# Three small TensorE jobs of the last tile moved into the second layer of the tile before it, and the last transposes moved between two parts of a projection

## The chip, the cores and the metric

The kernel runs on one core of a Trainium2 chip, as one launch. The metric is the device time of one execution in microseconds; three timed runs of the kernel before have a median of 997.88 us (997.44 to 998.05). The profile is of a further execution of 996.12 us, whose span from the first to the last instruction is 994.1 us.

## What is computed

Input x is 4 x 1024 rows of 512 values. Each row is normalised (mean and variance), and the normalised rows xn go through two branches whose results are added to x:

```
x  = L0_attn_x
xn = layernorm(x)
x  = x + attn(xn) + ffn(xn)

attn: q, k, v = xn@Wq, xn@Wk, xn@Wv ; rotary on q and k ; 16 heads of 32
      per chunk of 128 rows: intra = ((q k^T) * dmask) v ; inter = (q * q_decay) kv ; kv carried on
      a = intra + inter ;  a = a * rsqrt(mean(a^2) + 1e-5) * rms_w ;  return a @ Wo
ffn:  W_syn and W_out made ternary (-1, 0, 1 times the mean of their absolute values)
      z = xn @ W_syn^T + b_syn            (2048 values a row)
      thresh = the 204th largest of the row ; hidden = relu(z) where z >= thresh, else 0
      return layernorm(xn + hidden @ W_out^T + b_out) * gamma + beta
```

## The kernel before

The 4096 rows are 32 tiles of 128 rows, T0 to T31. Every engine has its own instruction stream, written out by hand: a prologue (weights), 31 steps of a software pipeline over the tiles, and `last_steps`, a list of what is left of T29, T30 and T31. Streams meet only through semaphores; `wait(engine, name, tile, ...)` stands in front of the instruction that needs it. There is no scheduler: the order in the code is the order on the engine. The change touches only `last_steps` of TensorE (PE) and VectorE (DVE) and the helpers that they call.

What the last steps are made of, by the names of the code:

- `network_high(T30)` and `network_low(T30)`: the second layer of the feed-forward branch of T30, 16 + 16 matmuls of 128x512 into the PSUM bank `p_ffn` (the hidden values are split into a high and a low fp16 half). The high half waits for a DMA transpose (`hiT`), the low half for another (`loT`).
- `squares_summed(T31)`: one matmul with a column of ones, which gives the sum of squares of each attention row of T31 (the squares were added up by GpSimd, POOL). `mean_square` on DVE reads it out of PSUM into `veR`; POOL raises it to -1/2 (`root_of_squares`); `factors` on DVE cuts the root into a power of two and a mantissa; ScalarE (ACT) makes a diagonal matrix of the powers (`diagonal`); `factors_spread` on PE spreads it over all partitions by one matmul; `attention_normalised` on DVE multiplies the attention rows by it; ACT rounds them to a high half (`attention_high`), POOL makes the low half (`attention_low`), and `attention_projected` on PE multiplies them with Wo: 12 matmuls of 128x512 into `p_wo`, the first eight with the high half, the last four with the low half.
- `segments(T31, k)`: 16 maxima of eight over segments of 128 values of a row, in four lots of four. `selection(T31)`: the 32 largest of those by four rounds of a maximum of eight and a replacement (lines 1485 and 1488), a pick of the threshold among them (line 1492, called `sel` below), and a flag for rows in which the threshold can't be trusted (`fail`). `last_failures` on PE sums the flag over the rows, `flags` and `threshold` on DVE read the sum and take the general way only if it is not zero.
- `last_hidden(q)`: DVE sets the values of a quarter of T31's row below the threshold to zero. `last_flipped(q)`: four PE transposes of 128x128 of that quarter into PSUM; `last_high` (ACT) and `last_low` (DVE) take the two halves out; `last_network` multiplies them with W_out.
- `network_out`, `out_stats`, `out_moments`, `out_root`, `out_shift`, `out_normalised`, `out_scaled`, `out_added`, `store`: the closing normalisation of a tile and its way out. T31's `network_out` waits until `out_added` of T30 has read the buffer `y`.

On PE the order of these is: second layer of T30 with the sum of squares between its halves, `factors_spread`, `last_failures`, `attention_projected`, then the four quarters. On DVE `mean_square(T31)` stands between the third and the fourth lot of `segments`, and `factors(T31)` between the last lot and `selection`.

Of the kernel before, what the change touches and what calls it, by code (L numbers as in the profile page):

```python
# [30 lines left out]
NB = N // P  # L31
# [19 lines left out]
def build(nc, x, Wq, Wk, Wv, Wo, rms_w, W_syn, b_syn, W_out, b_out, gamma, beta,  # L51
          t_rot, t_dmask, t_qdec, t_kdec, t_rc, t_keep, t_ident, t_iota, out):
    ctx = ExitStack()
    with ctx:
# [749 lines left out]
        def _(pe):  # L804
# [182 lines left out]
                wait(pe, "diag_ready", u, 1, 1)  # L987
                nc.tensor.matmul(p_wo[:, P:2 * P], ones16, diag, start=True, stop=True).then_inc(S["factors_spread"], 1)

            def network_high(d):  # L990

                wait(pe, "hiT", d, 16, 16)
                wait(pe, "y_ready", d, 1, 0)
                if d.n == 0:
                    for q in range(4):
                        pe.wait_ge(S[f"outT{q}"], 16)
                for k in range(NB):
                    nc.tensor.matmul(p_ffn, hT[:, k, :], woutT[:, k, :], start=k == 0, stop=False)  # L998

            def network_low(d):  # L1000

                wait(pe, "loT", d, 16, 16)
                for k in range(NB):
                    last = nc.tensor.matmul(p_ffn, hT[:, NB + k, :], woutT[:, k, :], start=False, stop=k == NB - 1)  # L1004
                last.then_inc(S["ffn_done"], 1)

            def attention_projected(u):

                wait(pe, "ah_ready", u, 1, 1)
                if u.n == 0:  # L1010
                    pe.wait_ge(S["wo_low"], 1)
                terms = [(l, w, g) for l, w in ((0, 0), (0, 1), (1, 0)) for g in range(HG)]
                for m, (l, w, g) in enumerate(terms):
                    if l and g == 0:
                        wait(pe, "al_ready", u, 1, 1)
                    last = nc.tensor.matmul(p_wo, ahl[:, l, g, :], wo[:, w, g, :], start=m == 0, stop=m == len(terms) - 1)  # L1016
                last.then_inc(S["wo_done"], 1)
# [53 lines left out]
            def last_failures():  # L1071

                wait(pe, "fail_ready", T31, 1, 1)
                wait(pe, "veR_ready", T31, 1, 1)
                nc.tensor.matmul(sbank[0][0:1, 1:2], fail, ones[:, 0:1], start=True, stop=True).then_inc(S["fail_all"], 1)

            def last_flipped(q):

                pe.wait_ge(S["hq_ready"], q + 1)
                wait(pe, "z_out", T31, 4, 4)  # L1080
                wait(pe, "P_ready", T31, 4, 4)
                for k in range(4):
                    last = nc.tensor.transpose(h_flips[q][:, k * P:(k + 1) * P],
                                               z[:, 1, (4 * q + k) * P:(4 * q + k + 1) * P], ident)
                last.then_inc(S["hq_flip"], 1)
# [11 lines left out]

            def last_steps():
                network_high(T29)
                failures(T30)  # L1100
                network_low(T29)
                q_transposed(T31)
                factors_spread(T30)
                scores(T31, 0)
                scores(T31, 1)
                scores(T31, 2)
                earlier_values(T31)
                attention_projected(T30)
                scores(T31, 3)
                values(T31, 0)  # L1110
                values(T31, 1)
                values(T31, 2)
                values(T31, 3)
                network_high(T30)
                squares_summed(T31)
                network_low(T30)
                wait(pe, "att_added", T31, 1, 0)
                factors_spread(T31)
                last_failures()
                attention_projected(T31)  # L1120

                last_flipped(0)
                last_flipped(1)
                last_network(0, "hq_high")
                last_network(0, "hq_low")
                last_network(1, "hq_high")
                last_flipped(2)
                last_network(1, "hq_low")
                last_flipped(3)
                last_network(2, "hq_high")  # L1130
                last_network(2, "hq_low")
                last_network(3, "hq_high")
                last_network(3, "hq_low")
# [7 lines left out]
        def _(dve):  # L1141
# [332 lines left out]
                nc.vector.scalar_tensor_tensor(masked, z[:, t.par, :], t2, z[:, t.par, :], ALU.is_le,  # L1474
                                               ALU.mult).then_inc(S["w_out"], 1)

            def selection(t):

                wait(dve, "sum3", t, 1, 1)
                nc.vector.tensor_scalar(rank, s3, -0.5, TOPK - N / 2, ALU.mult, ALU.add).then_inc(S["top_step"], 1)  # L1480
                wait(dve, "seg_done", t, 16, 16)
                nc.vector.tensor_reduce(m8, cand[:, 0, :].rearrange("p (s k) -> p s k", k=8)[:, :, 7], AX.X,
                                        ALU.max).then_inc(S["top_step"], 1)
                for r in range(RANKS // 8):
                    nc.vector.max(top[:, 8 * r:8 * r + 8], cand[:, r % 2, :]).then_inc(S["top_step"], 1)  # L1485
                    if r < RANKS // 8 - 1:
                        wait(dve, "top_step", t, 12, 3 + 2 * r)
                        nc.vector.match_replace(cand[:, (r + 1) % 2, :], top[:, 8 * r:8 * r + 8], cand[:, r % 2, :],  # L1488
                                                -BIG).then_inc(S["top_step"], 1)
                        wait(dve, "top_step", t, 12, 4 + 2 * r)  # L1490
                wait(dve, "top_step", t, 12, 9)
                nc.vector.scalar_tensor_tensor(sel, iota, rank, top, ALU.is_equal, ALU.mult,  # L1492
                                               accum_out=val).then_inc(S["top_step"], 1)
                wait(dve, "top_step", t, 12, 10)

                nc.vector.tensor_scalar(pre, val, 0.0, None, ALU.is_le).then_inc(S["top_step"], 1)
                nc.vector.tensor_scalar(s1, m8, val, None, ALU.is_gt).then_inc(S["top_step"], 1)
                wait(dve, "top_step", t, 12, 12)
                nc.vector.tensor_scalar(fail, pre, s1, None, ALU.max).then_inc(S["fail_ready"], 1)
# [81 lines left out]
            def last_steps():  # L1581
                z_chunk(T31, 3)
                flags(T30, p_wo[0:1, 0:1])
                state_moved(T30)
                mean_square(T30)
                threshold(T30)
                next_guess(T30)
                factors(T30)
                hidden(T30, z[:, 0, :])
                wait(dve, "guess_ready", T31, 1, 1)  # L1590
                nc.vector.tensor_scalar(pre, nt0, off, None, ALU.subtract).then_inc(S["nt_step"], 1)
                first_step(T31)
                q_decayed(T31)
                network_out(T29)
                attention_normalised(T30)
                second_step(T31)
                below(T31)
                probs(T31, 0)
                probs(T31, 1)
                out_stats(T29)  # L1600
                out_moments(T29)
                probs(T31, 2)
                probs(T31, 3)
                segments(T31, 0)
                segments(T31, 1)
                attention_added(T30)
                out_shift(T29)
                segments(T31, 2)
                mean_square(T31)
                segments(T31, 3)  # L1610
                factors(T31)
                selection(T31)

                attention_normalised(T31)
                flags(T31, sbank[0][0:1, 1:2])
                threshold(T31)
                last_hidden(0)
                network_out(T30)
                last_hidden(1)
                last_low(0)  # L1620
                last_hidden(2)
                last_low(1)
                last_hidden(3)
                out_stats(T30)
                out_moments(T30)
                last_low(2)
                out_shift(T30)
                last_low(3)
                attention_added(T31)

                network_out(T31)
                out_stats(T31)
                out_moments(T31)
                wait(dve, "yst", T31, 4, 3)
                nc.vector.scalar_tensor_tensor(y, y, mvD[:, 0:1], gam, ALU.subtract, ALU.mult).then_inc(S["t_ready"], 1)
                dve.wait_ge(S["t_ready"], 1)
                wait(dve, "rD_ready", T31, 1, 1)
                wait(dve, "out_stored", T31, 16, 0)
                wait(dve, "att_added", T31, 1, 1)
                nc.vector.scalar_tensor_tensor(o, y, rD, slot(xr, T31), ALU.mult, ALU.add).then_inc(S["out_ready"], 1)  # L1640
# [60 lines left out]
```

## Time and profile before

| what | value |
|---|---|
| timed runs, median (lowest to highest) | 997.88 us (997.44 to 998.05) |
| profiled execution | 996.12 us |
| its span | 994.1 us |
| mean granted TensorE clock | 0.982 |
| busy, share of the span | PE 94%, DVE 83%, POOL 73%, ACT 59%, PE weight loads 49% |
| chain that ended last, by engine | PE 77%, DVE 12%, issue 4%, DMA 3%, POOL 2% |

The span and the busy shares are of the profiled execution; what lies around the span is the rest of its 996.12 us. A busy share is an average over 31 alike steps and the stretches at both ends, so it says little on the last 30 us, which are read from the timeline of each engine and the chain of waits there.

### The profile page before, as it was taken

What the parts mean: (1) busy time and instruction counts of PE and PEld (TensorE: products, weight loads), DVE (VectorE), ACT (ScalarE), POOL (GpSimd) and SP (SyncE); (2) the same over time, 40 slices, a digit from 0 to 9 for tenths busy, and PEclk for the clock granted to TensorE, in tenths of its full rate; (3) what the DMA queues carried; (4) which work ended last, traced back from release to release, by engine and by line L of the source; (5) the groups of instructions that cost most, each with busy time, mean ns of one, the idle gap of its engine ahead of it and who ended that gap; (6) DMA issues with size and microseconds to landing.
All of it is one profiled execution on the core that took longest, in us unless ns stands there. A gap on an engine that the chain in (4) does not pass through costs nothing.

```text
span 994.1 us, 19271 instructions
## 1 busy us (share of the span) xinstructions
PE 932.7 (94%) x6771; PEld 484.8 (49%) x6771; DVE 827.5 (83%) x2294; ACT 583.9 (59%) x777; POOL 727.8 (73%) x653
## 2 busy tenths in 40 slices
PE   5856999999999999999999999999999999999976
PEld 2433455554555555554555555545555545455533
DVE  6888888888888888888888888888888888888876
ACT  6869456566555565665555665655565665555641
POOL 1844688686887886887877868696886868788543
PEclk9978999999999999999999999999999999999989
DMA  9866644654565456556554654654455547554450
GB/s 323 215 232 128 117 88 85 116 110 94 117 109 100 83 92 118 99 104 117 100 98 85 102 117 93 110 117 97 91 86 112 112 92 118 104 103 82 76 96 32
DMA packets 322371, 111.08 MB, mean 112 GB/s; under 512 B 308448, under 2 KB 308704, under 8 KB 321504
## 3 DMA queue, kind: packets, MB, share of 16 engines
q1 hardware_dynamic: 318432, 102.42, 52.7%
q10 hardware_dynamic: 3840, 7.41, 2.1%
q8 instruction: 54, 0.88, 0.4%
q14 instruction: 45, 0.37, 0.1%
HBM read 24.34 MB, written 8.39 MB: 33 GB/s over the span
## 4 chain that ended last, share of the span: by engine, by line
PE 77%; DVE 12%; issue 4%; DMA 3%; POOL 2%; ACT 0%; SPq 0%; ACTq 0%; DVEq 0%; POOLq 0%
PE proj L890 42%; PE p_ffn L1004 10%; PE p_wo L1016 8%; PE p_ffn L998 5%; PE p_av L962 3%; PE sbank L953 3%; PE p_av L973 3%; DVE top L1485 2%; DVE cand L1488 2%; DVE sel L1492 2%; DVE cand L1374 2%; DMA area<-in_L_ffn_W_syn_dram 1%; PE sbank L898 1%; DMA area<-in_L_attn_Wk_dram 1%; PE sbank L1058 1%
## 5 line engine op out<-in xcount | busy, mean ns | idle before, releaser
L890 PE MATMUL proj<-wqkv,xT 128*128 128x512 f16 x1152 | 261.0, 384 | 2.3 <-DVE area L1267 2.2
L890 PE MATMUL proj<-wsynT,xT 128*128 128x512 f16 x1024 | 240.6, 384 | 0.0
L890 PEld LDWEIGHTS proj<-wqkv,xT 128*128 128x128 f16 x1152 | 112.1, 99 | 130.7 <-issue 8.6
L890 PEld LDWEIGHTS proj<-wsynT,xT 128*128 128x128 f16 x1024 | 95.5, 98 | 101.7 <-issue 3.3
L1267 DVE SCALAR_TENSOR_TENSOR area<-proj,c,gb 128x512 f32<-128x512 f32 x128 | 95.5, 746 | 55.8 <-PE proj L890 55.8
L717 POOL TENSOR_TENSOR hl<-area,hl 128x2048 f16<-128x2048 f32 x31 | 127.0, 4098 | 5.9 <-ACT hl L534 5.9
L998 PE MATMUL p_ffn<-woutT,area 128*128 128x512 f16 x496 | 113.7, 383 | 2.7 <-DMA area<-hl 2.7
L448 ACT ACTIVATE area<-area 128x1024 f16<-128x1024 f32 x64 | 64.1, 1048 | 83.2 <-POOL area L671 83.2
L1004 PE MATMUL p_ffn<-woutT,area 128*128 128x512 f16 x496 | 112.4, 380 | 0.0
L1374 DVE MAX8 cand<-area 128x8 f32<-128x128 f32 x512 | 108.0, 278 | 1.1
L722 POOL TENSOR_TENSOR ahl<-pair_a,ahl 128x512 f16<-128x512 f32 x32 | 37.0, 1158 | 90.4 <-DVE area L1474 87.8
L1474 DVE SCALAR_TENSOR_TENSOR area<-area,c 128x2048 f32<-128x2048 f32 x32 | 75.3, 2352 | 29.1 <-POOL hl L717 29.0
L1016 PE MATMUL p_wo<-wo,ahl 128*128 128x512 f16 x384 | 90.0, 384 | 1.6 <-ACT ahl L411 1.1
L506 ACT ACTIVATE diag<-ident,c 128x128 bf16<-128x128 f32 x32 | 12.8, 401 | 128.5 <-DVE c L1355 128.5
L539 ACT ACTIVATE pair_b<-pair_b,c 128x512 f32<-128x512 f32 x31 | 25.2, 813 | 99.6 <-DVE c L1468 99.6
L637 POOL TENSOR_TENSOR c<-c 128x1 f32<-128x1 f32 x32 | 18.6, 582 | 83.4 <-DVE c L1257 83.4
L1426 DVE SCALAR_TENSOR_TENSOR area<-area,c 128x2048 f32<-128x2048 f32 x31 | 78.7, 2539 | 0.0
L998 PEld LDWEIGHTS p_ffn<-woutT,area 128*128 128x128 f16 x496 | 49.0, 103 | 55.5 <-DMA area<-hl 3.0
L676 POOL TENSOR_TENSOR area<-area 128x512 f16<-128x512 f32 x64 | 73.6, 1171 | 2.4 <-ACT area L448 2.4
L1004 PEld LDWEIGHTS p_ffn<-woutT,area 128*128 128x128 f16 x496 | 46.1, 98 | 52.3
L515 ACT ACTIVATE Pr<-area,c 128x2048 f16<-128x2048 f32 x32 | 63.6, 1988 | 8.2 <-DVE c L1311 8.2
L534 ACT ACTIVATE hl<-area 128x2048 f16<-128x2048 f32 x31 | 59.2, 1910 | 11.3 <-DVE area L1426 11.3
(232 smaller groups left out, 1822.6 us busy)
## 6 DMA issues: line engine op xcount, KB each, us to landing
xrn<-in_L_attn_x_dram SPq DMA_DIRECT2D x32, 256.0 KB, 3.0
out_dram<-pair_b SPq DMA_DIRECT2D x32, 256.0 KB, 2.1
woutT<-in_L_ffn_W_syn_dram ACTq DMA_DIRECT2D x2, 1024.0 KB, 11.1
area<-in_L_ffn_W_syn_dram ACTq DMA_DIRECT2D x2, 1024.0 KB, 11.9
woutT<-in_L_ffn_W_out_dram SPq DMA_DIRECT2D x2, 1024.0 KB, 11.5
area<-in_L_attn_Wq_dram ACTq DMA_DIRECT2D x1, 1024.0 KB, 6.8
area<-in_L_attn_Wk_dram ACTq DMA_DIRECT2D x1, 1024.0 KB, 9.6
area<-in_L_attn_Wv_dram ACTq DMA_DIRECT2D x1, 1024.0 KB, 11.8
```

Of the source, the lines that this page charges most:

```text
L448: nc.scalar.activation(qks[:, m, :, 0:2 + m:1 + m, :], src.unsqueeze(2).to_broadcast([P, H, 2, DH]), ACT.Copy).then_inc(S["qk_hi"], 1)
L515: nc.scalar.activation(unused, z[:, t.par, :], ACT.Sign, bias=nt0, accum_out=s1).then_inc(S["sum1"], 1)
L676: nc.gpsimd.tensor_tensor(qks[:, m, :, 2 - m, :], qk[:, b.par, m * E:(m + 1) * E].rearrange("p (h d) -> p h d", h=H), qks[:, m, :, 0, :], ...
L717: nc.gpsimd.tensor_tensor(hl[:, 1, :], src, hl[:, 0, :], ALU.subtract).then_inc(S["lo_ready"], 1)
L890: last = nc.tensor.matmul(bank, xT[:, b.par, k, :], w, start=m == 0, stop=m == len(pairs) - 1)
L998: nc.tensor.matmul(p_ffn, hT[:, k, :], woutT[:, k, :], start=k == 0, stop=False)
L1004: last = nc.tensor.matmul(p_ffn, hT[:, NB + k, :], woutT[:, k, :], start=False, stop=k == NB - 1)
L1016: last = nc.tensor.matmul(p_wo, ahl[:, l, g, :], wo[:, w, g, :], start=m == 0, stop=m == len(terms) - 1)
L1267: nc.vector.scalar_tensor_tensor(z[:, b.par, n * 512:(n + 1) * 512], proj[(b.par + 3 + n) % 2], gs, gb[:, n * 512:(n + 1) * 512], ALU.mult ...
L1374: nc.vector.max(cand[:, 0, 8 * n:8 * n + 8], masked[:, n * SEG:(n + 1) * SEG]).then_inc(S["seg_done"], 1)
L1426: nc.vector.scalar_tensor_tensor(dst, z[:, u.par, :], thr, z[:, u.par, :], ALU.is_ge, ALU.mult).then_inc(S["h_ready"], 1)
L1474: nc.vector.scalar_tensor_tensor(masked, z[:, t.par, :], t2, z[:, t.par, :], ALU.is_le, ALU.mult).then_inc(S["w_out"], 1)
```

## The change

Four edits, all in the last steps:

1. `squares_summed(T31)` is issued in the middle of `network_high(T30)` (after 8 of its 16 matmuls) instead of behind it.
2. `last_failures` and `factors_spread(T31)` are issued in the middle of `network_low(T30)`, instead of behind it and in the other order.
3. `last_flipped(0)` is issued inside `attention_projected(T31)`, between its eight matmuls with the high half and its four with the low half, instead of behind it.
4. On DVE all four lots of `segments(T31)` and the first two rounds of `selection(T31)` come ahead of `mean_square(T31)`, and `factors(T31)` comes behind `selection`, instead of ahead of it.

No instruction is added or removed; ACT, POOL and SP keep their order.

```diff
-            def network_high(d):
+            def network_high(d, halfway=None):
...
                 for k in range(NB):
+                    if k == NB // 2 and halfway:
+                        halfway()
                     nc.tensor.matmul(p_ffn, hT[:, k, :], woutT[:, k, :], start=k == 0, stop=False)
...
-            def network_low(d):
+            def network_low(d, halfway=None):
...
                 for k in range(NB):
+                    if k == NB // 2 and halfway:
+                        halfway()
                     last = nc.tensor.matmul(p_ffn, hT[:, NB + k, :], woutT[:, k, :], start=False, stop=k == NB - 1)
...
-            def attention_projected(u):
+            def attention_projected(u, between=None):
...
                 for m, (l, w, g) in enumerate(terms):
+                    if l and g == 0 and between:
+                        between()
                     if l and g == 0:
                         wait(pe, "al_ready", u, 1, 1)
...
+            def last_sums():
+                last_failures()
+                wait(pe, "att_added", T31, 1, 0)
+                factors_spread(T31)
...
-                network_high(T30)
-                squares_summed(T31)
-                network_low(T30)
-                wait(pe, "att_added", T31, 1, 0)
-                factors_spread(T31)
-                last_failures()
-                attention_projected(T31)
-
-                last_flipped(0)
+                network_high(T30, lambda: squares_summed(T31))
+                network_low(T30, last_sums)
+                attention_projected(T31, lambda: last_flipped(0))
+
                 last_flipped(1)
...
-            def selection(t):
+            def selection(t, between=None):
...
                 for r in range(RANKS // 8):
+                    if r == 2 and between:
+                        between()
                     nc.vector.max(top[:, 8 * r:8 * r + 8], cand[:, r % 2, :]).then_inc(S["top_step"], 1)
...
                 segments(T31, 2)
-                mean_square(T31)
                 segments(T31, 3)
+                selection(T31, lambda: mean_square(T31))
                 factors(T31)
-                selection(T31)
```

How the instructions stand in PE's stream in the last steps, first before. `p_ffn` is the bank of T30's second layer, `sbank0<-ones,pair_a` the sum of squares, `p_wo<-diag` the spread of the factors, `sbank0<-ones,c` the sum of the flag, `p_wo<-wo,ahl` the last projection, `proj0<-ident` the transposes of the first quarter; a line's number is that of its own kernel.

```order
L998 MATMUL p_ffn<-woutT,area1 128x512 [waits y_ready,hiT]
L998 MATMUL p_ffn<-woutT,area1 128x512 x15
L1023 MATMUL sbank0<-ones,pair_a 128x1 [waits P_ready,sq_sum]
L1004 MATMUL p_ffn<-woutT,area1 128x512 [waits loT]
L1004 MATMUL p_ffn<-woutT,area1 128x512 x15
L988 MATMUL p_wo<-diag,ones16 128x128 [waits diag_ready,att_added]
L1075 MATMUL sbank0<-ones,c 1x1 [waits veR_ready,fail_ready]
L1016 MATMUL p_wo<-wo,ahl 128x512 [waits ah_ready]
L1016 MATMUL p_wo<-wo,ahl 128x512 x7
L1016 MATMUL p_wo<-wo,ahl 128x512 [waits al_ready]
L1016 MATMUL p_wo<-wo,ahl 128x512 x3
L1083 MATMUL proj0<-ident,area1 128x128 [waits P_ready,z_out,hq_ready]
```

The same place of PE's stream now:

```order
L1000 MATMUL p_ffn<-woutT,area1 128x512 x7
L1029 MATMUL sbank0<-ones,pair_a 128x1 [waits P_ready,sq_sum]
L1000 MATMUL p_ffn<-woutT,area1 128x512 x8
L1008 MATMUL p_ffn<-woutT,area1 128x512 [waits loT]
L1008 MATMUL p_ffn<-woutT,area1 128x512 x7
L1081 MATMUL sbank0<-ones,c 1x1 [waits veR_ready,fail_ready]
L988 MATMUL p_wo<-diag,ones16 128x128 [waits diag_ready,att_added]
L1008 MATMUL p_ffn<-woutT,area1 128x512 x8
L1022 MATMUL p_wo<-wo,ahl 128x512 [waits ah_ready]
L1022 MATMUL p_wo<-wo,ahl 128x512 x7
L1094 MATMUL proj0<-ident,area1 128x128 [waits P_ready,z_out,hq_ready]
L1022 MATMUL p_wo<-wo,ahl 128x512 [waits al_ready]
```

The sum of squares has moved up by eight matmuls, the flag's sum and the spread by eight, and four transposes (the first stands here) have moved ahead of the projection's last four matmuls.

DVE's stream from the last lot but one of T31's maxima on, before. `cand<-area1` are the maxima of the segments, `c<-sbank0` is `mean_square`, the line that waits for `rstdR_ready` the first of `factors`, `top` the rounds of `selection`.

```order
L1374 MAX cand<-area1 128x8 x3
L1391 TENSOR_SCALAR c<-sbank0 128x1 [waits ss_done]
L1374 MAX cand<-area1 128x8 [waits top_step,w_out]
L1374 MAX cand<-area1 128x8 x3
L1355 TENSOR_SCALAR c<-c 128x1 [waits diag_ready,rstdR_ready]
L1357 TENSOR_SCALAR c<-c 128x1
L1360 TENSOR_SCALAR c<-c 128x1 [waits factor_step]
L1480 TENSOR_SCALAR c<-c 128x1 [waits sum3]
L1482 TENSOR_REDUCE c<-cand 128x1 [waits seg_done]
L1485 MAX top<-cand 128x8
```

The end of `selection` and what follows it on DVE now (the two rounds ahead of these rows are the ones that have moved ahead of `mean_square`):

```order
L1496 MATCH_REPLACE cand<-top,cand 128x128 [waits top_step]
L1397 TENSOR_SCALAR c<-sbank0 128x1 [waits ss_done,top_step]
L1493 MAX top<-cand 128x8
L1496 MATCH_REPLACE cand<-top,cand 128x128 [waits top_step]
L1493 MAX top<-cand 128x8 [waits top_step]
L1500 SCALAR_TENSOR_TENSOR sel,c<-iota,c,top 128x32 [waits top_step]
L1504 TENSOR_SCALAR c<-c 128x1 [waits top_step]
L1505 TENSOR_SCALAR c<-c 128x1
L1507 TENSOR_SCALAR c<-c 128x1 [waits top_step]
L1361 TENSOR_SCALAR c<-c 128x1 [waits diag_ready,rstdR_ready]
L1363 TENSOR_SCALAR c<-c 128x1
L1366 TENSOR_SCALAR c<-c 128x1 [waits factor_step]
```

Behind the wait for the sum of squares DVE now has two rounds, the pick, the flag and then the factors; before, it had four maxima, the factors and the whole of `selection`.

## Rows read from the trace of the kernel before

**Rows 1.** The page, its first line.

```profile
span 994.1 us, 19271 instructions
```

**Rows 2.** Chain that ended last, 957 to 994 us: start us, us, what.

```profile
964.20 5.32 PE p_ffn L998 x16
...
974.25 0.69 DVE pair_a L1367
...
978.88 0.60 ACT area L600
...
988.18 0.76 DVE pair_b L1452
```

**Rows 3.** Timeline of PE, 964 to 988 us: start, us, engine, line, op, [idle before].

```profile
969.35 0.28 PE L1023 MATMUL sbank<-ones,pair_a 128*128 128x1 f32 x2
969.49 3.61 PE L1004 MATMUL p_ffn<-woutT,area 128*128 128x512 f16 x16
972.94 0.22 PE L988 MATMUL p_wo<-diag,ones 128*128 128x128 bf16 x1
974.38 0.19 PE L1075 MATMUL sbank<-ones,c 128*1 128x1 f32 x2 [1.23 <-DVE c L1499]
975.64 2.76 PE L1016 MATMUL p_wo<-wo,ahl 128*128 128x512 f16 x12 [1.07 <-ACT ahl L411]
978.24 1.16 PE L1083 MATMUL proj<-ident,area 128*128 128x128 f32 x8
979.53 2.76 PE L1093 MATMUL p_ffn<-woutT,area 128*128 128x512 f16 x12
...
983.43 0.60 PE L1083 MATMUL sbank<-ident,area 128*128 128x128 f32 x4
983.87 3.62 PE L1093 MATMUL p_ffn<-woutT,area 128*128 128x512 f16 x16
```

**Rows 4.** Timeline of PE in an earlier step, around a spread of factors.

```profile
924.38 0.22 PE L988 MATMUL p_wo<-diag,ones 128*128 128x128 bf16 x1
924.44 2.75 PE L890 MATMUL proj<-wqkv,xT 128*128 128x512 f16 x12
```

**Rows 5.** Timeline of VectorE: one pick of an earlier step, and the last steps.

```profile
944.93 1.15 DVE L1492 SCALAR_TENSOR_TENSOR sel<-iota,c,top 128x32 f32<-128x32 f32 x1
...
969.66 0.16 DVE L1391 TENSOR_SCALAR c<-sbank 128x1 f32<-128x1 f32 x1 [5.11 <-PE sbank L1023]
...
972.47 0.29 DVE L1485 MAX8 top<-cand 128x8 f32<-128x128 f32 x1
...
973.51 0.25 DVE L1492 SCALAR_TENSOR_TENSOR sel<-iota,c,top 128x32 f32<-128x32 f32 x1
...
974.12 0.21 DVE L1499 TENSOR_SCALAR c<-c 128x1 f32<-128x1 f32 x1
...
976.19 1.18 DVE L1572 SCALAR_TENSOR_TENSOR area<-area,c 128x512 f32<-128x512 f32 x1
```

**Rows 6.** Line 1492 over the span: ns min/median/max, first and last start.

```profile
L1492 DVE SCALAR_TENSOR_TENSOR sel<-iota,c,top x32: 252/716/1210, 85.0 to 973.5; 128x32 f32<-128x32 f32 x32
```

**Rows 7.** Timeline of GpSimd in the last steps.

```profile
964.29 0.46 POOL L733 TENSOR_TENSOR pair_a<-pair_a 128x128 f32<-128x128 f32 x1
969.90 0.55 POOL L711 TENSOR_TENSOR c<-c 128x1 f32<-128x1 f32 x1 [5.15 <-DVE c L1391]
970.42 1.27 POOL L738 TENSOR_TENSOR pair_b<-pair_b,gam 128x512 f32<-128x512 f32 x1
...
975.67 1.15 POOL L722 TENSOR_TENSOR ahl<-pair_a,ahl 128x512 f16<-128x512 f32 x1 [2.64 <-ACT ahl L411]
```

**Rows 8.** Timeline of ScalarE, the diagonal of T31.

```profile
970.70 0.40 ACT L506 ACTIVATE diag<-ident,c 128x128 bf16<-128x128 f32 x1 [6.08 <-DVE c L1355]
```

**Rows 9.** Stretches: busy us of PE, PEld, DVE, ACT, POOL; granted clock, DMA, GB/s.

```profile
966.00:967.00 1.00, 1.00 (x3) 0.29 (x2) 0.00 (x0) 0.00 (x0) 0.00 (x0) 0.50 0.84 154
...
974.00:975.00 1.00, 0.19 (x2) 0.09 (x2) 0.94 (x4) 0.04 (x1) 0.00 (x0) 1.00 0.59 221
```

## The prediction

> **What bounds the kernel now.** I read the page first. Its time is one execution's span, 994.1 us [rows 1], of a profiled time of 996.12 us, so 2.0 us lie around the span; the median of the timed runs is 997.88 us, 1.8 us above the profiled execution. The sum is made on the profiled one and carried over as a difference.
>
> Only the last steps change, so the second view is the chain of waits at the end, and there the reader is to see which engine hands to which. The second layer of T30 starts at 964.20, when its transposed hidden values have landed [rows 2]. From there PE is the thread: the chain leaves it for DVE after the sum of squares, comes back through `attention_normalised` at 974.25, and leaves PE again for ACT's copy of the first transposes at 978.88 [rows 2]. The third view, PE's timeline, shows what that costs. PE has three holes: 1.23 us before the flag's sum at 974.38, 1.07 us before the last projection at 975.64 [rows 3], and a short one before the first quarter's layer at 979.53, worked out below. From 979.53 on it has none: 12 matmuls, transposes at 983.43, sixteen more to 983.87 + 3.62 = 987.49 [rows 3]. The kernel's last output then starts at 988.18 [rows 2], when T30's own output chain releases the buffer; that chain hangs on ACT behind the fourth quarter's transposes (983.43), so it moves with PE.
>
> A full matmul costs PE (972.94 - 969.49) / 16 = 0.2156 us [rows 3]. The first layer half took 969.35 - 964.20 = 5.15 us for sixteen [rows 2, 3] against 3.45 for the second: 1.70 us were lost because the granted clock was 0.50, the 1.2 GHz level [rows 9], after PE had stood idle for the transposed values.
>
> **The change, part by part.**
>
> *Sum of squares in mid-layer.* Its input is ready: POOL's last addition ends at 964.29 + 0.46 = 964.75 [rows 7]. Eight matmuls at half clock end at 964.20 + 8 x 0.431 = 967.65. There it costs PE what it cost before, 969.49 - 969.35 = 0.14 us [rows 3]; if the clock is still low, at most twice that, so the low half starts at 969.49 to 969.63. From its start to DVE's reading took 969.66 - 969.35 = 0.31 [rows 3, 5], at half clock 0.62 at most: DVE reads it at 967.96 to 968.27 instead of 969.66. I take the early end, as the clock was to rise about there.
>
> *DVE behind that wait.* Before, DVE stood 5.11 us in front of `mean_square` [rows 5]; four maxima and two rounds now fill that. What is left is two rounds, the pick and the flag. With 0.16 for `mean_square`, the third round starts at 968.12. From the third round to the pick: 973.51 - 972.47 = 1.04 [rows 5], so 969.16. Here a new collision comes in. POOL takes the root 969.90 - 969.66 = 0.24 after `mean_square`, and at 0.76 after it multiplies T29's output for 1.27 us [rows 5, 7]: now 968.72 to 969.99, right over the pick. The pick takes 0.25 us in the last step but 1.15 in the step before [rows 5]; over the kernel its 32 rows lie between 252 and 1210 ns [rows 6], so in many steps something holds it. The Trainium skill (SBUF — State Buffer, "SBUF: two separate sides") says that a DVE operation with two SBUF inputs and a GpSimd operation lock each other out for a whole instruction; the pick has two, the maxima one. The spread of the pick's rows agrees with it. I therefore let the pick end just behind POOL, at 970.04, where a free one would end at 969.41: 0.63 lost. The factors follow 974.25 - 973.76 = 0.49 after the pick's end [rows 2, 5]: 970.53. ACT starts the diagonal within the 0.21 us of such a small operation [rows 5] and takes 0.40 [rows 8]: ready at 971.14, at the late end 971.45.
>
> *Flag and spread in mid-layer.* The middle of the low half is 969.49 + 8 x 0.2156 = 971.21. The flag's sum (two tiny passes, which I price like the sum of squares, 0.14) puts the spread at 971.35; the diagonal is there 0.21 earlier (late case: 971.49 against 971.45). So PE should not stall, but this is tight. Behind a spread in mid-stream the next matmul followed after 0.06 [rows 4]; its result is there after 0.22. The low half goes on at 971.41 and leaves PE free at 971.41 + 8 x 0.2156 = 973.13.
>
> *Last projection.* The normalisation starts at about 971.60; the projection could start 975.64 - 974.25 = 1.39 behind that [rows 2, 3], at 972.99. PE is free at 973.13, so PE decides: 975.64 - 973.13 = 2.51 us won. This is also where both big holes go: there is enough layer left behind the spread to hide normalisation and rounding.
>
> *First transposes inside the projection.* They start at 973.13 + 8 x 0.2156 = 974.85. DVE must have cut the first quarter: before, 976.19 - 974.25 = 1.94 behind the normalisation, 1.18 us long, with POOL's low half starting at 975.67 beside it [rows 5, 7]. All three move together, so 973.54 + 1.18 = 974.72, 0.13 in time. Four transposes cost 983.87 - 983.43 = 0.44 [rows 3]; the four last matmuls 0.86; the second four transposes start at 976.15 and end their turn at 976.59. (DVE needs T30's output, 0.76 [rows 2], and the second quarter before them, about 1.5 in all: 976.22, so up to 0.07 late.) ACT copies the first quarter 978.88 - 978.24 = 0.64 behind the transposes' start, for 0.60 [rows 2, 3]: done at 976.09, in time. The quarter's layer starts at 976.59 instead of 979.53. Before, projection and eight transposes would have let it start at 975.64 + 12 x 0.2156 + 0.88 = 979.11: the third hole was 0.42.
>
> **Sum:** 2.51 + 0.42 = 2.93 us, less up to 0.07; I take 2.9. All behind 979.53 moves as a block, since PE has no hole there and the output chain hangs on its transposes. ACT and POOL do the same work in the same order. The profiled execution would come to 996.12 - 2.9 = 993.2, and the timed median to 997.88 - 2.9 = 995.0 us.
>
> **Rivals.**
>
> *A. The clock rises late.* The sum of squares, one column wide, lands at 967.65, just as the clock comes back (0.50 at 966 [rows 9]). If the rise were put off by as long again, another 1.70 us would go: 2.9 - 1.7 = 1.2 won, 996.7 us. For it: the small job sits at the worst moment. Against: PE idle for most of 974 to 975 left the clock at 1.00 [rows 9]; 0.14 us should not matter. Chance 0.10.
>
> *B. The pick waits for both of POOL's operations.* Then it ends 1.3 us later, the diagonal comes at about 972.4, PE stalls 1.1 us in mid-layer, and 1.8 are won: 996.1. Against: none of 32 picks took over 1210 ns [rows 6], about one operation of POOL. Chance 0.06.
>
> *C. More is won.* In the timed runs before, the 2.3 us of holes may have taken the clock down, as the wait before 964.20 did; the change closes them. By the 1.70 of the first layer half, that gives 2.9 + 1.7 = 4.6: 993.3 us. For it: the timed runs are 1.8 us above the profiled one. Against: in the trace the clock stayed at 1.00 through the holes. The Trainium skill (TensorE: Matmul & The Clock Gate, Part 1) says that the same kernel shows different numbers of slow matmuls from run to run; no trace here shows that. Chance 0.12.
>
> *D. Slower.* Each small job in mid-layer keeps the clock at 0.50. A matmul then costs 0.2156 more, and from 14 of them (2.9 / 0.2156) nothing is won. If it lasts through the rest of T30's layer, 8 + 16 matmuls, 5.2 us go and the kernel is 2.3 slower: 1000.2. For it: two jobs now cut the run that brings the clock back. Against: as in A, and much longer. Chance 0.04.
>
> That the change does nothing is excluded: the order shows the moves, and the three holes are in the trace.
>
> **How the numbers follow.** The forecast has 0.68, A 0.10, B 0.06, C 0.12, D 0.04. 0.2%, or 2.0 us, is about what a measurement of this kernel can tell from no change; its bound is 995.9. The forecast's own range, with run-to-run and the tight margins (0.1 to 0.2 us at three places in a row), is 994.3 to 996.0, and 0.03 of its chance lies above the bound. So faster 0.65 + 0.12 = 0.77, same 0.03 + 0.10 + 0.06 = 0.19, slower 0.04. The range, 993.2 to 996.8, takes in A, B and most of C.
>
> **What would show it.** In the changed trace: no hole of PE from about 964.2 to the last matmul near 984.6; the sum of squares near 967.7, `mean_square` near 968.0; a pick of about 0.9 us beside POOL; the diagonal ready just ahead of the spread near 971.35; the projection near 973.1, the first quarter's layer near 976.6; the last output at 985.2 or so. Wrong would be: a hole in the middle of the low half (the pick or the diagonal late), a hole before the projection (the normalisation decides after all), a granted clock at 0.50 beyond 968, or a last output that waits more than 0.7 us behind PE.

## The result, and the profile after

Seven timed runs of the changed kernel have a median of 994.09 us (991.36 to 996.18), seven of the kernel before 997.88 us (996.26 to 1000.57). The ratio is 0.9958, with a 95% interval of 0.9941 to 0.9975: faster by 2.5 to 5.9 us, where 2.9 were forecast. Timed once more against 35 runs of the kernel before, on another occasion, the ratio was 0.9975 (0.9959 to 0.9990), 1.0 to 4.1 us. Both intervals hold the forecast's 0.997. Single runs of one kernel lie up to 7 us apart on one occasion, so the traces, not the times, say which step won what.

The page's first line after answers to [rows 1]; the profiled execution took 992.76 us.

```profile
span 990.8 us, 19272 instructions
```

The chain that ended last, start and length in us, answers to [rows 2]:

```profile
963.74 3.01 PE p_ffn L1000 x8
...
974.63 0.45 PE proj L1094 x4
975.08 0.02 issue
975.11 0.61 ACT area L600
...
984.86 0.76 DVE pair_b L1458
```

The chain now stays on PE from the first matmul of T30's second layer until ACT copies the first quarter's transposes. The trip through DVE's normalisation is gone. From that first matmul to the start of the last `network_out`, a distance called L below, it takes 984.86 - 963.74 = 21.12 us; before it took 988.18 - 964.20 = 23.98. So 2.86 of the 3.3 us between the two spans were won in this stretch. Up to `selection` of T30 the two executions ran level (this pick starts at 944.90 after, 944.93 before [rows 5]), and the other 0.4 us came in before the layer: its transposed values landed earlier, though the change touches nothing there.

PE's timeline after, which answers to [rows 3]:

```profile
963.74 3.01 PE L1000 MATMUL p_ffn<-woutT,area 128*128 128x512 f16 x8 [2.34 <-DMA area<-hl]
966.54 0.42 PE L1029 MATMUL sbank<-ones,pair_a 128*128 128x1 f32 x2
966.82 2.35 PE L1000 MATMUL p_ffn<-woutT,area 128*128 128x512 f16 x8
969.01 1.89 PE L1008 MATMUL p_ffn<-woutT,area 128*128 128x512 f16 x8
970.83 0.19 PE L1081 MATMUL sbank<-ones,c 128*1 128x1 f32 x2
970.95 0.23 PE L988 MATMUL p_wo<-diag,ones 128*128 128x128 bf16 x1
971.02 1.89 PE L1008 MATMUL p_ffn<-woutT,area 128*128 128x512 f16 x8
972.74 1.89 PE L1022 MATMUL p_wo<-wo,ahl 128*128 128x512 f16 x8
974.47 0.60 PE L1094 MATMUL proj<-ident,area 128*128 128x128 f32 x4
974.91 1.03 PE L1022 MATMUL p_wo<-wo,ahl 128*128 128x512 f16 x4
975.77 0.61 PE L1094 MATMUL proj<-ident,area 128*128 128x128 f32 x4
976.22 2.75 PE L1104 MATMUL p_ffn<-woutT,area 128*128 128x512 f16 x12
```

No row but the first has an idle time before it: the holes of 1.23 and 1.07 us are closed, and so is the short one ahead of the first quarter's layer (it comes back in a kernel below when edit 3 is taken out).

DVE, ACT and POOL behind the sum of squares, which answer to [rows 5, 7, 8]:

```profile
967.07 0.16 DVE L1397 TENSOR_SCALAR c<-sbank 128x1 f32<-128x1 f32 x1 [0.31 <-PE sbank L1029]
...
968.18 0.95 DVE L1500 SCALAR_TENSOR_TENSOR sel<-iota,c,top 128x32 f32<-128x32 f32 x1
...
971.22 0.69 DVE L1373 SCALAR_TENSOR_TENSOR pair_a<-p_wo,pair_a 128x512 f32<-128x512 f32 x1 [1.15 <-PE p_wo L988]
...
973.17 1.19 DVE L1580 SCALAR_TENSOR_TENSOR area<-area,c 128x512 f32<-128x512 f32 x1
```

```profile
969.79 0.40 ACT L506 ACTIVATE diag<-ident,c 128x128 bf16<-128x128 f32 x1 [5.26 <-DVE c L1361]
```

```profile
967.82 1.26 POOL L738 TENSOR_TENSOR pair_b<-pair_b,gam 128x512 f32<-128x512 f32 x1
```

DVE's wait for the sum of squares fell from 5.11 to 0.31 us. The pick took 0.95 us beside POOL's multiplication, which ran from 967.82 to 969.08. The diagonal was ready at 970.19, 0.76 ahead of the spread, and DVE now stands 1.15 us waiting for that spread: PE and not DVE's chain decides, in this execution.

The granted clock (the column behind the busy times), which answers to [rows 9]:

```profile
966.00:967.00 1.00, 1.00 (x5) 0.72 (x4) 0.69 (x4) 0.00 (x0) 0.00 (x0) 0.50 0.73 133
967.00:968.00 1.00, 1.00 (x4) 0.37 (x3) 0.86 (x5) 0.00 (x0) 0.69 (x2) 0.61 0.00 0
968.00:969.00 1.00, 1.00 (x6) 0.42 (x5) 0.96 (x2) 0.00 (x0) 1.00 (x1) 1.00 0.00 0
```

### The profile page after: what moved, and what is told of

Same layout as the page of the kernel before. It is cut to its first block, busy times and chain, and to the rows that moved or that the text cites. A ratio compares the mean times of both kernels' runs of the same rounds, so it can differ in the third digit from the quotient of the medians.

```text
span 990.8 us, 19272 instructions
## 1 busy us (share of the span) xinstructions
PE 932.2 (94%) x6771; PEld 485.1 (49%) x6771; DVE 828.1 (84%) x2294; ACT 583.9 (59%) x777; POOL 727.2 (73%) x653
## 4 chain that ended last, share of the span: by engine, by line
PE 78%; DVE 12%; issue 4%; DMA 3%; POOL 2%; ACT 0%; SPq 0%; ACTq 0%; DVEq 0%; POOLq 0%
PE proj L890 42%; PE p_ffn L1008 11%; PE p_wo L1022 8%; PE p_ffn L1000 5%; PE p_av L962 3%; PE sbank L953 3%; PE p_av L973 3%; DVE sel L1500 2%; DVE top L1493 2%; DVE cand L1496 2%; DVE cand L1380 2%; DMA area<-in_L_ffn_W_syn_dram 1%; PE sbank L898 1%; DMA area<-in_L_attn_Wk_dram 1%; PE sbank L1064 1%
```

## The experiments

Two distances serve for all: L, as above, and M, from the first matmul of the layer's low half to the last `network_out`, which leaves out the high half with its changing clock. "High half" is from its first matmul to that of the low half, the sum of squares in it or behind it. A granted clock of 1.00 is the 2.4 GHz level and 0.50 the 1.2 GHz level; "full clock" and "half clock" below say at which level part or all of that high half ran. Each row of distances is one profiled execution; the ratio is of several timed runs, whose clock in the layer is not known. A kernel that was run once has no ratio.

| kernel | high half | clock there | M | L | ratio of times to before (95%) |
|---|---|---|---|---|---|
| before | 5.29 | 0.50 in part | 18.69 | 23.98 | |
| changed | 5.27 | 0.50 in part | 15.85 | 21.12 | 0.9958 (0.9941 to 0.9975) |
| before_again | 3.60 | 1.00 | 18.71 | 22.31 | 0.9996 (0.9984 to 1.0009) |
| after_again | 3.75 | 1.00 | 16.65 | 20.40 | 0.9975 (0.9959 to 0.9990) |
| sq_and_order | 4.92 | 0.50 in part | 17.66 | 22.58 | 0.9988 (0.9979 to 0.9997) |
| no_flip_move | 5.27 | 0.50 in part | 16.26 | 21.53 | 0.9989 (0.9977 to 1.0002) |
| flip_only | 5.16 | 0.50 in part | 18.40 | 23.56 | not compared |
| fill_before | 3.95 | 1.00 | 18.35 | 22.30 | 0.9996 (0.9978 to 1.0014) |
| fill_after | 3.83 | 1.00 | 16.69 | 20.52 | 0.9970 (0.9952 to 0.9987) |
| pool_first | 5.28 | 0.50 in part | 15.86 | 21.14 | 0.9966 (0.9950 to 0.9982) |
| fill_pool_first | 3.60 | 1.00 | 15.96 | 19.56 | not compared |
| out_early | 5.27 | 0.50 in part | 15.20 | 20.47 | 0.9956 (0.9935 to 0.9976) |
| two | 6.52 | 0.50 throughout | 15.19 | 21.71 | 0.9952 (0.9939 to 0.9965) |
| all_three | 3.60 | 1.00 | 15.19 | 18.79 | 0.9948 (0.9933 to 0.9963) |

**Both kernels once more.** No edit.

> The kernel before, unchanged, profiled and timed once more. Measure: L, from the first matmul of T30's second layer to the start of the last network_out (before 964.20 to 988.18 = 23.98 us; changed kernel 963.74 to 984.86 = 21.12 us). Theory (the change won 2.9 us by filling PE's holes, the rest of the measured 3.8 us is the spread of runs): L 23.9 to 24.1 again, granted clock 1.00 through the holes, ratio to the kernel before 0.998 to 1.002. Rival (in other executions the holes of 2.3 us bring the clock down): clock 0.50 somewhere after the last projection's start and L up to 25.7.

> The changed kernel, unchanged, profiled and timed once more. Theory: L 21.0 to 21.3 again, ratio near 0.997 (2.9 us). Rival (the change wins more than PE's holes): ratio again 0.996 or less, 3.8 us and more, with L still 2.9 below that of before.

Both came in an execution in which T30's layer ran at full clock throughout. PE's timeline of the kernel before, and then of the changed one, in those executions:

```profile
966.71 3.63 PE L998 MATMUL p_ffn<-woutT,area 128*128 128x512 f16 x16 [2.37 <-DMA area<-hl]
...
970.31 3.61 PE L1004 MATMUL p_ffn<-woutT,area 128*128 128x512 f16 x16
...
975.22 0.19 PE L1075 MATMUL sbank<-ones,c 128*1 128x1 f32 x2 [1.24 <-DVE c L1499]
976.48 2.76 PE L1016 MATMUL p_wo<-wo,ahl 128*128 128x512 f16 x12 [1.07 <-ACT ahl L411]
```

```profile
967.28 1.90 PE L1000 MATMUL p_ffn<-woutT,area 128*128 128x512 f16 x8 [2.17 <-DMA area<-hl]
...
973.20 0.19 PE L1081 MATMUL sbank<-ones,c 128*1 128x1 f32 x2 [0.27 <-DVE c L1507]
973.78 0.22 PE L988 MATMUL p_wo<-diag,ones 128*128 128x128 bf16 x1 [0.40 <-ACT diag L506]
...
975.56 1.89 PE L1022 MATMUL p_wo<-wo,ahl 128*128 128x512 f16 x8
```

The kernel before has the same two holes, and M is the same to 0.02 us. But L was neither 23.9 to 24.1 nor longer: it was 1.67 shorter, since the layer's high half lost nothing to the clock. In the changed kernel a hole has come up that the first trace did not have: PE waits 0.27 us for the flag and 0.40 for the diagonal in the middle of the low half. L is then only 22.31 - 20.40 = 1.91 below that of before, against 2.86 at half clock, and not the 21.0 to 21.3 expected. DVE's and POOL's rows of that execution show why:

```profile
970.51 0.16 DVE L1397 TENSOR_SCALAR c<-sbank 128x1 f32<-128x1 f32 x1
970.58 0.28 DVE L1493 MAX8 top<-cand 128x8 f32<-128x128 f32 x1
...
971.62 0.96 DVE L1500 SCALAR_TENSOR_TENSOR sel<-iota,c,top 128x32 f32<-128x32 f32 x1
```

```profile
971.26 1.27 POOL L738 TENSOR_TENSOR pair_b<-pair_b,gam 128x512 f32<-128x512 f32 x1
```

PE has issued the sum of squares at 969.01, but DVE gets to it only at 970.51, straight from its second round and without a wait. Here PE is the faster of the two, and the pick again loses 0.7 us beside POOL. The rival for the kernel before, that the holes bring the clock down, did not show: the clock stayed at 1.00 through them.

**The sum of squares and DVE's order alone.**

```diff
-                network_low(T30, last_sums)
-                attention_projected(T31, lambda: last_flipped(0))
+                network_low(T30)
+                wait(pe, "att_added", T31, 1, 0)
+                factors_spread(T31)
+                last_failures()
+                attention_projected(T31)
+                last_flipped(0)
```

> Edits 1 and 4 alone: sum of squares in mid-layer and VectorE's new order; flag's sum, spread and transposes stand behind the layer and the projection as before. Theory: the spread comes at the layer's end, 8.7 us behind its first matmul, the projection 0.25 + 1.39 us later, at 10.4 (before 11.44, changed 9.00): 1.1 us won, L 22.9, ratio 0.999. Rival (VectorE's chain and not the spread's place decided): the projection near 9.0 and L near 21.5.

```profile
971.99 0.22 PE L988 MATMUL p_wo<-diag,ones 128*128 128x128 bf16 x1
972.13 0.19 PE L1081 MATMUL sbank<-ones,c 128*1 128x1 f32 x2
973.65 2.76 PE L1022 MATMUL p_wo<-wo,ahl 128*128 128x512 f16 x12 [1.33 <-ACT ahl L411]
```

These PE rows show the spread at the layer's end without a wait, and the projection 1.66 behind it, where 1.64 was expected. M fell by 18.69 - 17.66 = 1.03 us: the theory, and not the rival. L is below the 22.9 expected because the clock came back sooner in the high half. So edits 1 and 4 together win one microsecond by themselves (they were not tried apart). The next 1.40 us (17.66 - 16.26, the next kernel) need the spread in mid-layer, where half a layer hides the way through DVE and ACT. These parts are from executions at half clock; at full clock they were not taken apart.

**All but the transposes, and the transposes alone.**

```diff
-                attention_projected(T31, lambda: last_flipped(0))
+                attention_projected(T31)
+                last_flipped(0)
```

> The changed kernel without edit 3: the first quarter's transposes stand behind the whole projection again. Theory: projection at 9.00 as in the changed kernel, then a hole of 0.4 us in PE before the first quarter's layer (ScalarE's copy): L 21.5, 0.4 above the changed kernel, 2.5 below the kernel before, ratio 0.9975. Rival (the transposes' place is hidden anyway): L 21.1.

The flip_only kernel has the old order everywhere, with `attention_projected(T31, lambda: last_flipped(0))` as its only change.

> The kernel before with edit 3 alone: the first quarter's transposes between the two parts of the projection. Theory: the 0.4 us hole ahead of the first quarter's layer goes, the holes of 1.23 and 1.07 stay; from the low half's first matmul to the last network_out 18.3 us (before 18.69). Rival (the second quarter's values come too late): PE waits ahead of the second transposes and 18.6 or more stay.

PE ahead of the first quarter's layer, first in no_flip_move, then the projection and transposes in flip_only:

```profile
976.35 0.82 PE L1104 MATMUL p_ffn<-woutT,area 128*128 128x512 f16 x3 [0.24 <-ACT area L600]
```

```profile
975.91 1.90 PE L1022 MATMUL p_wo<-wo,ahl 128*128 128x512 f16 x8 [1.07 <-ACT ahl L411]
977.69 0.66 PE L1094 MATMUL proj<-ident,area 128*128 128x128 f32 x4
978.18 1.03 PE L1022 MATMUL p_wo<-wo,ahl 128*128 128x512 f16 x4
```

Without edit 3 PE waits again for ACT's copy, and M is 16.26 - 15.85 = 0.41 longer, as expected. (The row's own idle time is only 0.24, but eight transposes from 975.06 on, at the prediction's 0.88 us, are done at 975.94, 0.41 ahead of it.) Alone, edit 3 won 18.69 - 18.40 = 0.29 instead of 0.4: the transposes start 977.69 - 975.91 = 1.78 behind the projection and not the 1.72 of eight matmuls, and take a little longer. The gain shows in both, and is no larger than the hole. The times alone do not separate these kernels: the intervals of sq_and_order, no_flip_move and the changed kernel, timed on the same occasion, overlap (ratios 0.9988, 0.9989 and 0.9975).

**The clock made the same.** Nine matmuls whose result nobody reads fill PE's hole ahead of the layer, in both kernels.

```diff
+            def filler(n):
+                wait(pe, "z_out", T31, 4, 4)
+                for k in range(n):
+                    nc.tensor.matmul(proj[0], ident16, wo[:, 0, k % KB, :], start=True, stop=True)
...
+                filler(9)
                 network_high(T30, lambda: squares_summed(T31))
```

> The kernel before with nine idle matmuls (identity times Wo into proj0, which nobody reads) in PE's hole ahead of T30's second layer, 1.9 us of work in a hole of 2.2 to 2.7; no result changes. L: first matmul of that layer to the start of the last network_out. Theory (the clock's level in that layer is set by the hole ahead of it and differs between executions: L was 23.98 at half clock at first, 22.31 at full clock in another execution of the same kernel): with the hole filled the layer runs at 1.00, L 22.2 to 22.4 in every execution, ratio to the kernel before 0.999. Rival (what PE did further back sets the level): the layer's first matmuls at 0.50 again and L near 24.

> The changed kernel with the same nine matmuls. Theory: layer at 1.00, PE waits in the middle of the low half for the flag and the diagonal (0.3 and 0.4 us), as in the execution at full clock: L 20.3 to 20.5, 1.9 below fill_before and not 2.9; ratio to the kernel before 0.997. Rival (the stall in mid-layer is a chance of one execution): L 19.6, 2.7 below fill_before.

With the hole filled the layer ran at 1.00 in all four kernels that have the filler; without it, part or all of the high half ran at 0.50 in eight of ten traces. PE's small jobs in mid-layer in fill_after:

```profile
970.14 0.19 PE L1087 MATMUL sbank<-ones,c 128*1 128x1 f32 x2 [0.30 <-DVE c L1514]
970.73 0.22 PE L988 MATMUL p_wo<-diag,ones 128*128 128x128 bf16 x1 [0.40 <-ACT diag L506]
```

At the same clock the change is worth 22.30 - 20.52 = 1.78 us, the wait in mid-layer of fill_after included (0.30 and 0.40 us): not a chance of one execution. L is the distance to compare here. In fill_before PE waited 0.21 us for the DMA of the low values ahead of the low half, and the hole ahead of the flag's sum was 0.87 instead of 1.23; this moves time from M, 18.35 there, into the high half, 3.95. In the times the filler itself does not show: the interval of fill_before, 0.9978 to 1.0014, holds the 1.7 us that L fell and also no gain at all.

**What holds the pick.**

```diff
                 squares_added(T31)
+                out_scaled(T29)
+                out_added(T29)
                 root_of_squares(T31)
-                out_scaled(T29)
-                out_added(T29)
                 attention_low(T31)
```

> The changed kernel with one move on GpSimd: T29's output multiplication and addition stand ahead of the root of T31's squares instead of behind it. Theory (the pick is held by that multiplication): the pick takes 0.25 to 0.3 us instead of 0.95, the diagonal is ready 0.6 us earlier; at full clock PE's wait in the low half falls from 0.67 to under 0.1 and L from 20.4 to 19.8, at half clock nothing was waiting and L stays 21.1. Rival (the pick is long because of its own accumulator): the pick still 0.95, L 20.4 or 21.1.

> The changed kernel with the idle matmuls and GpSimd's move alone: the case at full clock with the pick set free. Theory: pick 0.25 to 0.3 us, PE's waits of 0.30 and 0.40 in the low half fall to 0.1 together or less, L 19.8 to 19.95 against 20.52 in fill_after. Rival (VectorE is late for another reason): the waits stay above 0.4.

The pick in pool_first, and PE's small jobs in mid-layer in fill_pool_first, which adds the filler:

```profile
968.10 0.25 DVE L1500 SCALAR_TENSOR_TENSOR sel<-iota,c,top 128x32 f32<-128x32 f32 x1
```

```profile
970.53 0.19 PE L1087 MATMUL sbank<-ones,c 128*1 128x1 f32 x2
970.77 0.22 PE L988 MATMUL p_wo<-diag,ones 128*128 128x128 bf16 x1
```

In pool_first POOL is at rest beside the pick, which takes 0.25 us instead of 0.95: POOL's operation made it long, and not the pick's own accumulator. The Trainium skill's rule (SBUF — State Buffer, "SBUF: two separate sides"), by which a DVE operation with two SBUF inputs and a GpSimd operation hold each other off for a whole instruction, agrees with this pair of numbers. In the changed kernel the pick's record ends 0.05 us behind POOL's (969.13 against 969.08), where a pick that began only then would have ended 0.25 behind it; so the price is shown here, and not every detail of the rule. At half clock M did not move (15.86 against 15.85), because nothing waited for the pick. At full clock PE's wait fell from 0.70 to 0.12 us (970.53 to 970.77, less the 0.12 that the flag's sum takes when nothing holds it up), and M from 16.69 to 15.96. L fell by 0.96 to 19.56, below the 19.8 to 19.95 expected; the other 0.23 us are the high half, 3.60 instead of 3.83.

**The output chain, and all together.**

```diff
-                last_low(2)
                 out_shift(T30)
+                last_low(2)
                 last_low(3)
...
-                last_high(3)
                 out_normalised(T30)
+                last_high(3)
```

> The changed kernel with T30's out_shift ahead of the third quarter's low half on VectorE, and T30's out_normalised ahead of the fourth quarter's high half on ScalarE. Theory (the last network_out waits 0.7 us behind PE's last matmul for T30's output chain, which stands behind those two): the chain ends 0.7 to 0.9 us earlier, the last network_out then follows PE's end within 0.1 us; from the low half's first matmul to the last network_out 15.25 us (half clock, 15.85 in the changed kernel) or 16.0 (full clock, 16.65): 0.6 won. Rival (ScalarE's copy, now 0.35 later, makes PE wait for the fourth quarter instead): a hole of PE of 0.3 us or more ahead of the last eight matmuls and nothing won.

`two` is the changed kernel with this edit and GpSimd's move, `all_three` has the nine idle matmuls besides.

> The changed kernel with pool_first and out_early, without the idle matmuls. Theory: at half clock L 20.5, at full clock 19.3; on average a little slower than all_three, ratio to the kernel before 0.995 to 0.9965. Rival (the idle matmuls cost something, by heat or by the projection ahead of them): two is faster than all_three by 0.5 us or more.

> The changed kernel with the nine idle matmuls, GpSimd's move (pool_first) and the earlier output chain (out_early). Theory: layer at 1.00, no wait in the low half, last network_out at PE's end: from L 20.52 (fill_after) less 0.65 less 0.6, L 19.2 to 19.4; ratio to the kernel before 0.9945 to 0.996. Rival (at full clock the low values' DMA or VectorE holds the layer instead): L 19.7 or more.

The last `network_out` on DVE in the changed kernel and in out_early:

```profile
984.86 0.75 DVE L1458 SCALAR_TENSOR_TENSOR pair_b<-p_ffn,c,xrn 128x512 f32<-128x512 f32 x1 [2.13 <-POOL pair_b L744]
```

```profile
983.80 0.75 DVE L1458 SCALAR_TENSOR_TENSOR pair_b<-p_ffn,c,xrn 128x512 f32<-128x512 f32 x1 [1.20 <-PE p_ffn L1104]
```

What ends its wait is now PE, no longer POOL, and M fell by 15.85 - 15.20 = 0.65 us, as expected. The change had left this time at the very end. The three edits together (all_three) give the shortest L, 18.79, less than the 19.2 to 19.4 expected: the high half took 3.60 us instead of the 3.83 of fill_after, and M fell to 15.19. Its layer started behind a DMA that came 0.45 us after the filler had ended, which gave DVE that much of a lead. The ratios of all_three, 0.9948, and of `two`, 0.9952, can't be told apart. Their traces differ by 2.92 us in L, all of it in the high half (6.52 against 3.60), but their medians by only 0.73, 992.71 against 991.98. Both are faster than the kernel before by about 5 us, and the traces put both ahead of the changed kernel in M by 0.66.

`two` also shows the clock at its worst. Its stretches, granted clock in the same column:

```profile
964.00:965.00 1.00, 0.98 (x3) 0.43 (x4) 1.00 (x7) 0.76 (x1) 0.92 (x3) 0.50 0.66 127
...
969.00:970.00 1.00, 1.00 (x4) 0.38 (x3) 0.89 (x8) 0.04 (x1) 0.00 (x0) 0.50 0.04 12
970.00:971.00 1.00, 1.00 (x6) 0.42 (x5) 0.21 (x1) 0.36 (x1) 0.00 (x0) 1.00 0.00 0
```

The 1.2 GHz level lasted through the whole high half, 6.52 us with the sum of squares in it, where the changed kernel took 5.27. So L of `two` was 21.71 where 20.5 was expected at half clock.

## Why the prediction came out as it did

**The holes and their sum held.** Forecast were 2.51 us ahead of the projection and 0.42 ahead of the first quarter's layer. Counted from the layer's first matmul, the projection started at 972.74 - 963.74 = 9.00 (forecast 8.93, before 11.44) and the quarter's layer at 12.48 (forecast 12.39, before 15.33): 2.44 and then 2.85 us in all. sq_and_order, no_flip_move and flip_only show that each part has its own hole. All behind moved as a block, as the forecast said: last output 2.86 earlier in L. All this is at half clock. That the trace after met the 2.93 so closely is in part luck: like the trace before, it fell into an execution with T30's layer at half clock.

**The sum of squares in mid-layer was mis-sized twice, both small.** It came 2.80 us after the layer's start and not 3.45, as the clock was still at 1.00 for the first matmuls: in both traces it fell at about 964.4 (0.68 before and 0.69 after from 964 to 965), and the layer had started at 964.20 before and at 963.74 after. DVE read the sum at 3.33, not at 3.76. And it cost PE 966.82 - 966.54 = 0.28 us, the upper of the two prices given, not the 0.14 taken. By luck the two nearly cancel: the high half took 5.27 us, where 969.49 - 964.20 = 5.29 were forecast.

**The collision at the pick was named, and is shown.** 0.95 us measured, 0.88 forecast. The margin behind it was 0.76 us and not 0.21, mostly because DVE had started 0.43 us earlier.

**"PE should not stall" is the step that failed**, in the executions at full clock. The working took the layer's pace from one trace, where the clock was at 0.50. At 1.00 PE reaches the middle of the low half earlier against DVE, which then comes last: 0.67 us of waiting in after_again, 0.70 in fill_after, and 1.8 to 1.9 us won instead of 2.9. The prediction called this place tight and listed a hole there as a sign of error. But its rivals A and D tied the clock to the change's own small jobs and C to the old holes; none had T30's layer itself at full clock.

**The rivals.** B, the pick behind both of POOL's operations, did not come: 0.95 and 0.96 us are one operation's worth. C, the clock falling in the old holes, was in neither trace of the kernel before. D, half clock through both halves, was in no trace; `two` has it through the high half, and in its low half it is at 1.00. A, a late rise, is open: the rise came late in `two`, one of six traces at half clock that have the sum of squares at this place, so the small job alone does not do it, and what does was not settled.

**The size in the times.** The measured medians differ by 3.8 us in the first comparison and 1.9 in the second. The traces give 2.9 at half clock and 1.8 to 1.9 at full clock. What is left lies within the spread of runs; which share of the timed runs had the layer at which clock is not known. Some of that spread arises long before the change: the first statistics of T0's values start at 47.87 us in the trace of before and at 50.35 in before_again, 2.5 us apart for the same kernel, and so is the first matmul of T30's layer (964.20 and 966.71); the spans differ by only 0.9, as L is 1.67 shorter in before_again.

```profile
47.87 0.69 DVE L1300 BATCH_NORM_STATS2 seed<-area 128x6 f32<-128x512 f32 x1
```

```profile
50.35 0.69 DVE L1300 BATCH_NORM_STATS2 seed<-area 128x6 f32<-128x512 f32 x1
```

## What to carry to other kernels

A small matmul whose result must travel through other engines belongs in the middle of a long run of matmuls, early enough that the rest of the run hides the trip; the gain is the hole in front of what waited for it, and no more. Work out such a margin for both levels of TensorE's clock: VectorE does not slow down with it (a maximum of `selection` took 0.28 or 0.29 us in the changed kernel while the clock was at 0.50, and the same in after_again at 1.00), and one trace shows only one of the cases. Where a small VectorE operation with two inputs in SBUF lies on the path, look at what GpSimd does at that moment: in the traces here a move of GpSimd's work cost nothing in M at half clock and gave 0.7 us back at full clock.

## What had not been expected of the hardware

The same sixteen matmuls and one sum took 3.60 us (all_three), 5.27 (changed) and 6.52 (`two`), with the granted clock at 1.00, at 0.50 in part and at 0.50 throughout. The idle time of PE ahead of them does not tell which: 2.37 us in before_again were followed by 1.00, 2.18 us in no_flip_move by 0.50. The Trainium skill (TensorE: Matmul & The Clock Gate, Part 1) says that the number of slow matmuls of one kernel differs from run to run; the traces agree, here in the last layer of a kernel whose granted clock is 0.98 on average. Nine idle matmuls ahead of the layer kept it at 1.00 in four traces of four, against two of ten without them.
